# Tokens are given slots in blocks of 64 as their leaf fills up, and are scattered group by group

**Trace summary.** How to read it: one execution, slowest core, us unless ns; L and a number is a source line. 1 busy time by engine, 2 the same in 40 slices (tenths; PEclk the granted TensorE clock), 3 DMA queues, 4 the chain that set the end, 5 groups by cost and what they waited for, 6 DMA issues and landing times.

```text
span 610.9 us, 13652 instructions
## 1 busy us (share of the span) xinstructions
PE 568.0 (93%) x5121; PEld 473.4 (77%) x5121; DVE 334.6 (55%) x903; ACT 191.6 (31%) x461; POOL 201.2 (33%) x170
## 2 busy tenths in 40 slices
PE   4699999999999999999999999887779999999795
PEld 4689989999988998899889998775656555555584
DVE  5546263545636364544735453644805888777365
ACT  5232022201221012311221112111004878877462
POOL 0042011200321021400420039020577777777473
PEclk9799999999999999999999999997889999999799
DMA  9699100200002000000000000028637999998445
GB/s 321 253 376 389 38 1 1 92 1 2 2 0 92 1 1 1 22 25 1 2 0 2 2 2 1 1 85 214 183 93 240 289 279 312 332 289 245 125 125 180
DMA packets 49403, 70.55 MB, mean 115 GB/s; under 512 B 6169, under 2 KB 40329, under 8 KB 48761
## 3 DMA queue, kind: packets, MB, share of 16 engines
q1 hardware_dynamic: 43004, 54.54, 26.8%
q0 software_dynamic: 6336, 15.15, 8.9%
HBM read 38.34 MB, written 31.33 MB: 114 GB/s over the span
## 4 chain that ended last, share of the span: by engine, by line
PE 87%; DVE 6%; issue 3%; ACT 1%; DMA 1%; POOL 1%; DVEq 0%; ACTq 0%
PE bank L1118 18%; PE bank L1157 11%; PE bank L1107 10%; PE bank L1076 8%; PE bank L1132 7%; PE bank L1145 7%; PE bank L1353 6%; PE bank L1324 5%; PE bank L1313 4%; PE bank L1333 3%; PE bank L1406 2%; PE bank L1362 2%; PE bank L1186 2%; PE bank L1386 1%; PE bank L1174 1%
## 5 line engine op out<-in xcount | busy, mean ns | idle before, releaser
L1118 PE MATMUL bank<-sb_xT,sb_arena 128*128 128x448 f32 (+1 forms) x576 | 120.6, 356 | 2.6 <-DVE sb_v_sb L773 1.9
L1118 PEld LDWEIGHTS bank<-sb_xT,sb_arena 128*128 128x128 f32 x576 | 99.3, 190 | 11.6 <-issue 3.8
L587 ACT ACTIVATE sb_q_sb<-bank,sb_cols_sb 128x448 f32<-128x448 f32 (+1 forms) x48 | 29.0, 604 | 192.1 <-PE bank L1118 192.1
L782 DVE TENSOR_SCALAR sb_k_sb<-bank,sb_cols_sb 128x448 f32<-128x448 f32 (+1 forms) x48 | 31.0, 645 | 92.6 <-PE bank L1118 92.6
L534 POOL DMA_INDIRECT xs<-over_xn_all,sb_x_raw x66 | 62.6, 948 | 40.8 <-DVE sb_x_raw L967 20.9
L1157 PE MATMUL bank<-sb_arena,sb_pairT 128*112 128x256 f32 x528 | 73.9, 288 | 0.0
L1107 PE MATMUL bank<-sb_arena,sb_xT 128*112 128x256 f32 x528 | 69.1, 288 | 1.4 <-DVE sb_xT L766 1.4
L1157 PEld LDWEIGHTS bank<-sb_arena,sb_pairT 128*112 128x112 f32 x528 | 64.7, 175 | 6.1 <-issue 0.4
L659 ACT ACTIVATE over_hid<-bank,over_w 64x64 f32<-64x64 f32 x162 | 50.3, 310 | 60.4 <-PE bank L1324 54.4
L1107 PEld LDWEIGHTS bank<-sb_arena,sb_xT 128*112 128x112 f32 x528 | 65.3, 181 | 2.3 <-issue 1.7
L594 ACT ACTIVATE sb_pairT<-bank 128x448 fp32r<-128x448 f32 (+1 forms) x48 | 24.7, 514 | 110.4 <-PE bank L1145 110.4
(11 more groups left out here) (113 smaller groups left out, 806.3 us busy)
## 6 DMA issues: line engine op xcount, KB each, us to landing
xs<-sb_xT SPq DMA_DIRECT2D x3, 3456.0 KB, 19.7
over_xs<-xs SPq DMA_DIRECT2D x81, 128.0 KB
ys<-over_y SPq DMA_DIRECT2D x81, 128.0 KB
sb_x_raw<-x SPq DMA_DIRECT2D x11, 672.0 KB, 6.2
over_w<-w SPq DMA_DIRECT2D x6, 1040.0 KB
sb_h_all<-weights SPq DMA_DIRECT2D x9, 512.0 KB, 5.5
out<-over_out SPq DMA_DIRECT2D x5, 448.0 KB, 3.4
xs<-over_xn_all,sb_x_raw POOLq DMA_INDIRECT x66, 2.6
```

Source lines behind the costliest of these rows:

```text
L1118: last = nc.tensor.matmul(bank[:, 0:nt * R], in_w(at, k, 128 * j, 128, a), xT[:, b, k, 0:nt * R], start=(n == 0), stop=(n == 5))
```

**Old kernel.**

| | before |
|---|---|
| time, median of 3 | 614.33 us |
| time of the profiled execution | 612.93 us |
| its span in the trace | 610.9 us |
| TensorE busy | 568.0 us (93%) |
| VectorE busy | 334.6 us (55%) |
| ScalarE busy | 191.6 us (31%) |
| GpSimd busy | 201.2 us (33%) |
| mean granted TensorE clock | 0.971 of full |
| chain that ended last | TensorE 87%, VectorE 6%, issue 3% |

**Reference program.**

```python
h = tokens(x, W, b, cls_token, pos_embedding)             # 64 x 37 x 256
n = layernorm(h)
q, k, v = heads16x64(n @ Wq + bq, n @ Wk + bk, n @ Wv + bv)
h = h + ((q @ k.T / 8) @ v) @ Wo + bo                     # no softmax

def fff(n, node_w, node_b, w1, b1, w2, b2):               # hard tree, depth 4
    cur = 0
    for _ in range(4):
        cur = 2 * cur + 1 + (n . node_w[cur] + node_b[cur] >= 0)
    leaf = cur - 15
    return relu(n @ w1[leaf] + b1[leaf]) @ w2[leaf] + b2[leaf]

n = layernorm(h)
q, k, v = fff(n, ...q), fff(n, ...k), fff(n, ...v)
out = h + softmax(q @ k.T / 16) @ v
```

**Patch.** A leaf takes its blocks as it needs them. After each group, `take_blocks` computes how many slots each leaf holds, in blocks of 64 rounded up; leaves that need a new block get the next free ones in order (`end_blocks`), `find_moved` and `place_tokens` give each token of the group its slot, in the leaf's old block or the new one, and `name_blocks` notes whose blocks the new ones are. So a group's slots are final when it is counted: groups 0 to 3 are scattered in the loop over groups, groups 4 and 5 after it. `xn2`, the normalised tokens of a group, has two buffers in place of one, and the second normalisation of groups 0 to 3 into `xn_all` (`keep`) is gone. The words are made by three small products on TensorE in place of VectorE operations. The filler ahead of the words is 16 products in place of 24, with 2 more behind the new products, and the 22 at the end are gone. In the diff, `step` issues an operation and waits for its end.

```diff
-        xn2 = sb("xn2", [R, GT, D])
+        xn2 = sb("xn2", [R, 2, GT, D])
...
-                if g:
-                    pool.wait_ge(t2_done, KD * g)
+                if 2 <= g < GROUPS - 2:
+                    pool.wait_ge(t2_done, KD * (g - 1))
+                    for tree in range(TREES):
+                        pool.wait_ge(scattered[tree], 16 * GT * (g - 1))
...
-            def keep(g):
-
-                pool.wait_ge(tok_done, 2 * (GROUPS - 1) + TAIL // 2)
-                pool.wait_ge(rstd2_ready, g + 1)
-                dst = xn_all[0:R, tiles_of(g, 0, GT), :]
-                centre(dst, g).then_inc(kept_step, 1)
-                pool.wait_ge(kept_step, g + 1)
-                scale(dst, g).then_inc(xn_kept, 1)
...
+            def scatter(g, tree):
+                pool.wait_ge(slots_ready, g + 1)
+                for t in range(width(g)):
+                    at = g * GT + t
+                    nc.gpsimd.indirect_dma_start(xs[tree][:, :], bass.IndirectOffsetOnAxis(ap=slots[:, tree, at:at + 1], axis=0),
+                                                 xn2_of(g)[:, t, :], None).then_inc(scattered[tree], 16)
...
-            for g in range(GROUPS - 2):
-                keep(g)
+                if g == 3:
+                    pool.wait_ge(zeroed, 16 * TREES)
+                if g >= 3:
+                    pool.wait_ge(xn2_ready, g - 2)
+                    for tree in range(TREES):
+                        scatter(g - 3, tree)
             normalise2(GROUPS - 2)
-            pool.wait_ge(zeroed, 16 * TREES)
-            pool.wait_ge(xn_kept, GROUPS - 2)
+            pool.wait_ge(xn2_ready, GROUPS - 2)
+            for tree in range(TREES):
+                scatter(GROUPS - 3, tree)
             pool.wait_ge(xn2_ready, GROUPS)
             for tree in range(TREES):
-                pool.wait_ge(slots_ready, tree + 1)
-                for t in range(TILES):
-                    nc.gpsimd.indirect_dma_start(xs[tree][:, :], bass.IndirectOffsetOnAxis(ap=slots[:, tree, t:t + 1], axis=0),
-                                                 xn_all[0:R, t, :], None).then_inc(scattered[tree], 16)
+                for g in range(GROUPS - 2, GROUPS):
+                    scatter(g, tree)
...
+            def read_counts(g):
                 dve.wait_ge(before_done, g + 1)
-                nc.vector.tensor_tensor(before[:, 0:nt, :], side[0:R, 0:nt * LR].rearrange("p (t l) -> p t l", l=LR),
-                                        seen[:, g % 2:g % 2 + 1, :].to_broadcast([R, nt, LR]), ALU.add).then_inc(rank_step, 1)
-                nc.vector.tensor_tensor(seen[:, (g + 1) % 2, :], side[0:R, GT * LR:(GT + 1) * LR], seen[:, g % 2, :],
-                                        ALU.add).then_inc(rank_step, 1)
-                dve.wait_ge(rank_step, 4 * g + 3)
-                nc.vector.tensor_tensor(before_own[:, 0:nt, :], before[:, 0:nt, :], chosen[:, tiles_of(g, 0, nt), :],
-                                        ALU.mult).then_inc(rank_step, 1)
-                dve.wait_ge(rank_step, 4 * g + 4)
-                nc.vector.tensor_reduce(rank[:, tiles_of(g, 0, nt), :].rearrange("p t e -> p (t e)"),
-                                        before_own[:, 0:nt, :].rearrange("p t (e l) -> p (t e) l", l=LEAVES),
-                                        AX.X, ALU.add).then_inc(rank_step, 1)
+                nc.vector.tensor_copy(counts[:, :, :].rearrange("p t l -> p (t l)"), side[0:R, 0:(GT + 1) * LR]).then_inc(counts_read, 1)
+                dve.wait_ge(counts_read, g + 1)
+            def take_blocks(g):
+                was, now = g % 2, (g + 1) % 2
+                step(nc.vector.tensor_tensor(seen[:, now, :], counts[:, GT, :], seen[:, was, :], ALU.add))
+                step(nc.vector.tensor_scalar(fresh[:, :], seen[:, now, :], 1.0 / B, (B - 0.5) / B - 0.5, ALU.mult, ALU.add))
+                step(nc.vector.tensor_scalar(turnover[:, :], fresh[:, :], ROUND, None, ALU.add))
+                step(nc.vector.tensor_scalar(held[:, now, :], turnover[:, :], -ROUND, float(B), ALU.add, ALU.mult))
+                step(nc.vector.tensor_tensor(fresh[:, :], held[:, now, :], held[:, was, :], ALU.subtract))
+                step(nc.vector.tensor_tensor_scan(turnover[:, :], thr_sb[:, 1, :], fresh[:, :], 0.0, ALU.mult, ALU.add))
+            def end_blocks(g):
+                was, now = g % 2, (g + 1) % 2
+                step(nc.vector.tensor_tensor(by_tree(ends[:, now, :]), by_tree(turnover[:, :]),
+                                             by_tree(ends[:, was, :])[:, :, LEAVES - 1:LEAVES].to_broadcast([R, TREES, LEAVES]),
+                                             ALU.add))
+                step(nc.vector.tensor_tensor(turnover[:, :], ends[:, now, :], held[:, now, :], ALU.subtract))
+                step(nc.vector.tensor_tensor(turnover[:, :], turnover[:, :], shift[:, was, :], ALU.subtract))
+                step(nc.vector.scalar_tensor_tensor(fresh[:, :], fresh[:, :], 0.0, turnover[:, :], ALU.is_gt, ALU.mult))
+                step(nc.vector.tensor_tensor(shift[:, now, :], shift[:, was, :], fresh[:, :], ALU.add))
+                nc.vector.tensor_tensor(seen_at[:, now, :], seen[:, now, :], shift[:, now, :], ALU.add)
+                step(nc.vector.tensor_tensor(held_at[:, now, :], held[:, now, :], shift[:, now, :], ALU.add))
+            def all_tiles(ap, nt):
+                return ap.unsqueeze(1).to_broadcast([R, nt, LR])
+            def find_moved(g):
+                nt, was = width(g), g % 2
+                step(nc.vector.tensor_tensor(before[:, 0:nt, :], counts[:, 0:nt, :], all_tiles(seen_at[:, was, :], nt), ALU.add))
+                step(nc.vector.tensor_tensor(moved[:, 0:nt, :], before[:, 0:nt, :], all_tiles(held_at[:, was, :], nt), ALU.is_ge))
+                step(nc.vector.tensor_tensor(moved[:, 0:nt, :], moved[:, 0:nt, :], all_tiles(turnover[:, :], nt), ALU.mult))
+            def place_tokens(g):
+                nt, cut = width(g), tiles_of(g, 0, width(g))
+                step(nc.vector.tensor_tensor(before[:, 0:nt, :], before[:, 0:nt, :], moved[:, 0:nt, :], ALU.add))
+                step(nc.vector.tensor_tensor(moved[:, 0:nt, :], before[:, 0:nt, :], chosen[:, cut, :], ALU.mult))
+                step(nc.vector.tensor_reduce(slot_of[:, 0:nt, :].rearrange("p t e -> p (t e)"),
+                                             moved[:, 0:nt, :].rearrange("p t (e l) -> p (t e) l", l=LEAVES), AX.X, ALU.add))
+                nc.vector.tensor_copy(slots[:, :, cut].rearrange("p e t -> p t e"), slot_of[:, 0:nt, :]).then_inc(slots_ready, 1)
+            def name_blocks(g):
+                step(nc.vector.tensor_scalar(past[:, :], ends[0:BLOCKS, (g + 1) % 2, :], digits_sb[:, 0:1], None, ALU.is_le))
+                step(nc.vector.tensor_reduce(leaf_now[:, :], by_tree(past[:, :]), AX.X, ALU.add))
+                step(nc.vector.scalar_tensor_tensor(leaf_new[:, :], leaf_now[:, :], float(LEAVES), leaf_now[:, :], ALU.is_lt, ALU.mult))
+                nc.vector.tensor_tensor(leaf_sum[:, :], leaf_sum[:, :], leaf_new[:, :], ALU.add).then_inc(named, 1)
+                dve.wait_ge(named, g + 1)
...
                     if j == 5 and g >= 2:
-                        rank_tokens(g - 2)
+                        read_counts(g - 2)
...
+                    if j == 5 and g >= 2:
+                        take_blocks(g - 2)
+                    if j == 6 and g >= 2:
+                        end_blocks(g - 2)
+                    if j == 7 and g >= 2:
+                        find_moved(g - 2)
+                    if j == 8 and g >= 2:
+                        place_tokens(g - 2)
+                    if j == 9 and g >= 2:
+                        name_blocks(g - 2)
...
-            rank_tokens(last_g - 1)
+            read_counts(last_g - 1)
+            take_blocks(last_g - 1)
+            end_blocks(last_g - 1)
+            find_moved(last_g - 1)
+            place_tokens(last_g - 1)
             route_bits(last_g)
             choose(last_g)
-            rank_tokens(last_g)
-            def step(last, n):
-                last.then_inc(sort_step, 1)
-                dve.wait_ge(sort_step, n)
-            dve.wait_ge(rank_step, 4 * GROUPS + 1)
-            step(nc.vector.tensor_scalar(filled[:, :], seen[:, GROUPS % 2, :], 1.0 / B, (B - 0.5) / B - 0.5, ALU.mult, ALU.add), 1)
-            step(nc.vector.tensor_scalar(ends[:, :], filled[:, :], ROUND, None, ALU.add), 2)
-            step(nc.vector.tensor_scalar(filled[:, :], ends[:, :], -ROUND, float(B), ALU.add, ALU.mult), 3)
-            step(nc.vector.tensor_tensor_scan(ends[:, :], thr_sb[:, 1, :], filled[:, :], 0.0, ALU.mult, ALU.add), 4)
-            step(nc.vector.tensor_tensor(starts[:, :], ends[:, :], filled[:, :], ALU.subtract), 5)
-            n = 5
-            for tree in range(TREES):
-                leaves = slice(tree * LEAVES, (tree + 1) * LEAVES)
-                step(nc.vector.tensor_tensor(start_own, chosen[:, :, leaves],
```

(112 more changed lines are left out.)

**Forecast.** The passage from attention to the trees was taken as the bound, with the block words as its new limit. 614.3 - 11.7 (earlier first transpose) + 0.7 (attention and cold TensorE) was given as 603.3 us; range 600.5 to 606.5.

**Effect.** New time over old: 0.9931, so faster.

The changed kernel took 609.54 us (median of 4 runs, 609.41 to 610.41) against 614.07 us for the kernel before (4 runs, 613.24 to 615.1): ratio 0.9931, 95% interval 0.9915 to 0.9947. It is faster by 0.7%, where 603.3 us had been forecast with a range from 600.5. The profiled execution took 609.46 us, its span is 607.7 us.

The account below looks back on a forecast made before the run.

Parts of the forecast that it names:

- the price of VectorE's added work in attention: Four earlier attention groups: about 5 us of VectorE work added to each, costing 0 to 0.5 us in all.
- The direction and the limiting chain: Passage from attention to trees: scatters leave the path, the block words become the limit; chance of faster 0.94.
- The durations of the single operations: VectorE's paging operations: about 0.22 us for 48 columns (0.19 us busy), up to 0.36 for 192.
- The way to the other side: Attention: delayed evictions make TensorE wait 3 us or more in each of four groups; near 616 us, slower 0.04.
- finding the slots of groups 4 and 5 at the end: After the last group: VectorE pages group 4 in 5.9 us and group 5 in 5 us.
- Finding group 4's slots ahead of the last group's bits: End of attention: group 4's paging stands ahead of the last bits, so the fillers begin 2.4 us later.
- The 16 fillers: TensorE products ahead of the words: 16/24 of 12.94 us, ending at 437.9.
- Product and cast: Behind the 16 fillers: the words stand at 438.9, against 441.1 before.
- the reading and the last fillers: Before the first transpose: TensorE reads the words in 11.3 us, then four fillers take 1.8 us.
- a cold TensorE at the start of the trees: Start of the trees: a somewhat cold TensorE may cost another 0.5 us.
- The steps behind keep their pace: Behind the first transpose: everything moves along with it, and the tree steps keep their pace.
- 11.7 us were forecast for the first transpose: Start of the trees: first transpose near 452.0 in place of 463.64, 11.7 us earlier.

**Why the prediction was right in its direction and wrong in its size.**

Forecast were 603.3 us, 11.0 less than before; measured were 609.54, 4.5 less. The step that failed is the price of VectorE's added work in attention, put at 0 to 0.5 us.

Main cause: in each of the four attention groups two small VectorE operations of `end_blocks` start as GpSimd's subtraction and multiplication of the second layer norm start, and are held until each of those ends: 1.91 and 1.94 us in place of 0.21. Attention ended 9.4 us late. With the seven operations of `end_blocks` put one step earlier, where GpSimd has no tensor work, the kernel took 604.5 us in place of 609.5, within the range that had been forecast (600.5 to 606.5). With seven such operations added at the place of `end_blocks` to the kernel before, and nothing else, it went from 613.4 to 624.2 us; one step earlier the same seven left it at 614.5 us, a difference within its noise.

- **The direction and the limiting chain: right.** The scatters were said to leave the way to the first tree step and the packed words of leaf numbers to become its limit. In the kernel after, tree 0's last scatter starts at 445.99 us and its tokens are being loaded from 452.40; the words are cast at 448.38, read by about 460, and the first transpose follows at 461.90.
- **The cost of the added VectorE work in attention: wrong, and the step that failed.** It was put at 0 to 0.5 us, because VectorE was busy 5.95 of 10 us and the pieces, 1 to 1.5 us each, stood behind a step's last eviction. Attention ended 9.4 us late (427.23 against 417.85). The durations of the single operations were right where nothing ran beside them: 0.19 us had been forecast on 48 columns and up to 0.36 on 192, and they took 0.19 to 0.21, one scan 0.26, and 0.34 to 0.36. What was left out is what GpSimd does at that moment: in step j = 6 a reciprocal on VectorE starts GpSimd's normalisation, and `end_blocks` stands right behind it. The window that the forecast was read from, 350 to 360 us, has no GpSimd work at all (0.00). The first of the four groups then lost 3.6 us: VectorE was held for 3.4 us, the key eviction and the next layer norm came late, TensorE idled 1.8 us, and after that it was granted half its clock for some 3 us. The next group lost 3.6 us as well, in the same way. The two behind it lost 1.2 and 1.5 us: there TensorE waited 0.8 and 1.5 us and its clock stayed at 1.00.
- **It could have been read from the trace before.** There the layer norm's `tensor_scalar` already met the same GpSimd work. The listing of that line in the kernel before (ns, min/median/max):

```profile
L759 DVE TENSOR_SCALAR sb_xn<-sb_h_all,sb_mv,sb_rstd x22: 400/404/1691, 21.5 to 365.3; 112x256 f32<-112x256 f32 x22
```

  An operation of 0.40 us took up to 1.69 us. The median hides it; the maximum tells it.
- **The 3.8 us that stayed when the collision was gone.** With `end_blocks` one step earlier attention still ended 3.8 us later than in the kernel before (421.67). There 13 operations stand in front of one value eviction, for which TensorE waited 5.1 us in place of 1.9. In the changed kernel this wait is 1.9 us as before, so it is a cost of the new place and no part of the 9.4 us: these are 5.9 us of waits behind the held operations and about 3.6 us at the lower clock behind two of them.
- **The way to the other side** was said to be that added pieces delay evictions so that TensorE waits 3 us or more in each of four groups, for 616 us. Late evictions did come, with 9.4 us over four groups and not the 12 or more that it needed; finding the slots of groups 4 and 5 at the end stretched little (6.15 and 5.5 us against 5.9 and 5). Why the evictions would be late, the hold by GpSimd, was not in it.
- **Finding group 4's slots ahead of the last group's bits: right.** 2.4 us were forecast; the first filler moved by 11.8 us, of which 9.4 are attention's: 2.4 are left.
- **The 16 fillers: 8.6 us forecast, 9.44 measured.** The mean granted clock over the fillers was 0.75, and 0.82 over the 24 of the kernel before; 12.94 x 16/24 x 0.82/0.75 is 9.4, so the clock carries this 0.8 us. The words waited for the fillers, for the last naming operation had started at 444.96. Product and cast took 0.5 us in place of 1.0, the reading and the last fillers the 11.3 and 1.8 us that were forecast, to 0.1 to 0.3 us. The further 0.5 us for a cold TensorE at the start of the trees did not come: its clock was 1.00 in the first 11 us of the tree steps, before and after. It came in the fillers.
- **The steps behind keep their pace: right to 1.5 us.** From the first transpose to the end it was 147.3 us before and 145.8 after. Scatters run beside 50 us of tree steps before and not after; whether they are what the 1.5 us are was not tested.

The sum of the span: 11.7 us were forecast for the first transpose, with what attention and a cold TensorE might cost kept apart from it (0.7 us). Less 9.4 in attention, less 0.8 for the fillers, and 0.2 back from the smaller terms gives the first transpose 1.7 us earlier; with the 1.5 us behind it 3.2 us, 610.9 to 607.7. The medians of the timed runs differ by 4.5 us, 1.3 us more than the two spans do; the profiled execution of the kernel before, 612.93 us, lies 1.1 us below its median.

**What to carry to other kernels.**

Before work is added to an idle stretch of VectorE, see what GpSimd runs at that moment: here a 0.2 us operation between SBUF tensors lasted until the GpSimd operation beside it ended, 1.9 us twice. Moving it took 5 us off the kernel; the new place must be looked at in the same way, for there it cost waits at another eviction. An engine's busy share says how much room there is, not when. And a wait of under 2 us on TensorE can cost twice itself, since the clock that it is granted behind it has to be counted too: two waits of 1.78 us cost 3.6 us each, while one of 1.5 us, with the clock at 1.00 behind it, cost 1.5.

**What the runs showed of the hardware.**

- **VectorE beside GpSimd.** Held up by a GpSimd operation for its whole length: `tensor_tensor` with both inputs in SBUF (0.21 us becomes up to 1.94) and `tensor_scalar` from SBUF to SBUF on float32 (0.19 becomes up to 1.91). One that starts while the GpSimd operation is under way is held for the rest of it: in the kernel after, a `tensor_tensor` on 192 columns that took 0.36 us elsewhere started at 231.61, beside a GpSimd addition that ended at 232.53, and took 1.14 us. Not held: the mask products of the scores, a `tensor_tensor` with one input in PSUM and one in SBUF, which took 1.14 us for two with GpSimd's addition beside them (230.01 in the kernel after) and 1.15 us without (221.25). The Trainium skill, page SBUF — State Buffer, section "Who interferes with whom", says that VectorE and GpSimd share one port pair as an exclusive lock, taken by a VectorE operation with two SBUF inputs if the GpSimd operation reads SBUF, and by `tensor_scalar` in its 2-port mode, and that the later of the two waits fully. The traces agree for the two-input form with 1.94 us. For `tensor_scalar`, held for 1.91 us, they fit the page if it ran in the 2-port mode; no row shows its mode.
- **TensorE's clock.** In the kernel after TensorE was busy throughout from 220 to 228 us, idle for 1.78 us up to 230.24 (busy 0.46 of 2.00 us from 228 to 230), and busy again; the granted clock was 1.00 until 230, 0.50 from 232 to 234 and 1.00 again from 236 us. In the kernel before, the stretch from 220 to 240 us had 1.00 throughout. Behind waits of 0.31 and 0.49 us (374 to 376 us) and of 1.48 us (up to 420.51) it stayed at 1.00.
- **Scatters beside the weights' loads.** In the kernel before, the first load of tree 0's tokens was issued 2.5 us after its last scatter started (460.44 and 457.90), in the kernel after 6.4 us (452.40 and 445.99). There the weights of two trees are loaded from 427.23 on, and the DMA share is 0.98 from 430 to 440 us and 0.84 from 440 to 450. It did not limit here, since the words came later; that the loads are the cause is argued, not shown.
